# An adaLN block with a mixture of experts: TensorE's loop over expert tiles as straight code

## What was changed

The loop of four passes with six steps each becomes 24 steps of straight code, joined to the two that already stood behind it. The tile number is then a constant in each step: in the waits, in the address of the expert number, and in the choice of the buffer. The expert number that was loaded again at the start of each pass is now carried over from the step before. The other engines' programs and the data are as before.

```diff
-UNROLL = 6
...
-            with pe.Fori(0, (TILES - 5) // UNROLL) as i:
-                e = expert_of(i * UNROLL + 2)
-                for n in range(UNROLL):
-                    e = expert_step(i * UNROLL + (n + 2), n % 2, e)
-            j = 2 + (TILES - 5) // UNROLL * UNROLL
-            e = expert_of(j)
-            for j in range(j, TILES - 3):
+            e = expert_of(2)
+            for j in range(2, TILES - 3):
                 e = expert_step(j, j % 2, e)
```

## What the kernel has to compute

```python
shared_out = silu(g_s) * u_s @ shared_w_down.T
probs = softmax(x2 @ gate_w.T)
topk_vals, topk_idx = top_k(probs, 2)            # then normalised to a sum of 1
gu = einsum('th,eih->eti', x2, w_gate_up)
g, u = split(gu, 2, axis=-1)
act = silu(g) * u
out_e = einsum('eti,ehi->eth', act, w_down)
moe_out = einsum('eth,te->th', out_e, combine)   # combine: the two weights of each token
return moe_out + shared_out
```

## The kernel as it stood

| what | value |
|---|---|
| median of 3 runs | 779.49 us (778.58 to 780.8) |
| profiled execution, its own time | 779.6 us |
| span of the profile | 778.0 us |
| PE busy | 706.8 us, 91% |
| DVE busy | 518.7 us, 67% |
| ACT busy | 364.8 us, 47% |
| mean granted TensorE clock | 0.957 of full speed |

### Its profile

The page is one execution under the profiler, slowest core; times in us unless marked ns, Lnnn a source line. Parts: engine busy times, 40 slices in busy tenths (PEclk is TensorE's granted clock), DMA queues, the critical chain, the costliest instruction groups (busy, mean ns, idle before and its releaser), DMA issues.

```text
span 778.0 us, 11172 instructions
## 1 busy us (share of the span) xinstructions
PE 706.8 (91%) x3173; PEld 290.7 (37%) x3174; DVE 518.7 (67%) x1042; ACT 364.8 (47%) x466; POOL 119.7 (15%) x118
## 2 busy tenths in 40 slices
PE   3996877999999999999999999995899999999993
PEld 2442352222222222222222222142564456676641
DVE  5682888888888888888888886049523134444335
ACT  2670305666766666666666667802420023333311
POOL 4000505000101001010010100125305200000055
PEclk9998898999999999999999999999669999999997
DMA  8658115310212402124024240052203325445255
GB/s 323 263 123 141 41 37 174 143 35 23 76 50 80 160 22 75 49 74 165 22 75 150 66 166 25 32 213 85 108 1 135 116 88 149 148 136 160 96 159 191
DMA packets 42426, 85.07 MB, mean 109 GB/s; under 512 B 9312, under 2 KB 19424, under 8 KB 40736
## 3 DMA queue, kind: packets, MB, share of 16 engines
q1 hardware_dynamic: 31744, 49.59, 21.0%
q0 software_dynamic: 6192, 27.00, 9.8%
q10 hardware_dynamic: 4464, 8.13, 2.8%
HBM read 53.71 MB, written 30.80 MB: 109 GB/s over the span
## 4 chain that ended last, share of the span: by engine, by line
PE 70%; DVE 12%; DMA 6%; issue 5%; ACT 3%; POOL 3%; SPq 1%; DVEq 0%; POOLq 0%; ACTq 0%
PE ps L1115 20%; PE ps L1271 14%; PE ps L1234 14%; PE ps L1256 13%; DVE mxh L866 6%; PE ps L1434 3%; DMA sgu_sb<-in_wqkv 2%; POOL wgu_sb L536 2%; PE ps L1408 2%; DMA r<-q_parts_d 1%; PE ps L1428 1%; DVE tmp L959 1%; ACT rx L631 1%; DMA r<-inv_d 1%; DMA wgu_sb<-moe_d,pos 1%
## 5 line engine op out<-in xcount | busy, mean ns | idle before, releaser
L866 DVE TENSOR_REDUCE mxh<-ps 128x1 f32<-128x512 f32 x512 | 319.7, 683 | 58.5 <-PE ps L1234 53.4
L631 ACT ACTIVATE rx<-ps 128x1024 f32<-128x1024 f32 x256 | 249.3, 1021 | 123.5 <-PE ps L1256 122.5
L1234 PE MATMUL ps<-r 96*128 (+1 forms) x512 | 172.8, 390 | 19.4 <-DVE mxh L866 13.1
L1256 PE MATMUL ps<-r 99*128 99x512 bf16 x512 | 154.3, 384 | 2.2 <-issue 1.5
L1271 PE MATMUL ps<-rx,r 128*32 128x512 f32 x1024 | 136.4, 605 | 0.7 <-ACT rx L631 0.7
L1234 PEld LDWEIGHTS ps<-r 96*128 96x128 bf16 x512 | 49.8, 97 | 136.1 <-DVE mxh L866 84.8
L1115 PE MATMUL ps<-r,sgu_sb 128*128 128x512 f32 x208 | 98.3, 633 | 2.0 <-ACT r L658 2.0
L1256 PEld LDWEIGHTS ps<-r 99*128 (+1 forms) x512 | 39.0, 97 | 128.4 <-ACT rx L631 58.9
L480 POOL TENSOR_TENSOR r<-r (+1 forms) x16 | 20.2, 1262 | 358.0 <-DMA r<-inv_d 358.0
L1058 DVE TENSOR_SCALAR r<-ps,mcol 128x128 f32<-128x128 f32 x124 | 42.2, 403 | 32.9 <-PE ps L1408 32.9
L1115 PEld LDWEIGHTS ps<-r,sgu_sb 128*128 128x128 f32 x208 | 42.2, 206 | 53.8 <-issue 51.2
(11 more groups left out here) (182 smaller groups left out, 500.0 us busy)
## 6 DMA issues: line engine op xcount, KB each, us to landing
r<-rows_d SPq DMA_DIRECT2D x31, 256.0 KB, 2.8
moe_d<-r ACTq DMA_DIRECT2D x31, 256.0 KB, 2.1
rows_d<-c_bc POOLq DMA_DIRECT2D x3, 2560.0 KB, 11.6
wgu_sb<-in_wmod SPq DMA_DIRECT2D x1, 4096.0 KB, 26.1
o_d<-r SPq DMA_DIRECT2D x16, 256.0 KB, 2.2
r<-in_wd SPq DMA_DIRECT2D x1, 4096.0 KB, 13.2
q_parts_d<-wgu_sb SPq DMA_DIRECT2D x16, 192.0 KB, 2.8
r<-q_parts_d SPq DMA_DIRECT2D x16, 192.0 KB, 3.4
```

What stands on the lines that cost most here:

```text
L631: nc.scalar.activation(probs[:, (2 * s + i) % 4, :], ps[:, 2 * i:2 * i + 2, :].rearrange("p b n -> p (b n)"), ACT.Exp, scale=DH ** -0.5).t ...
L866: V.reduce_max(mxh[:, half, u:u + 1], bank, AX).then_inc(max_read, 1)
L1234: T.matmul(bank, q_ring[0:KROWS, par, half, hd, (t % 4) * P:(t % 4 + 1) * P], keys(g, 0, KROWS, kh * HALF, HALF), start=True, stop=True).t ...
L1256: last = T.matmul(ps[:, 2 * i + j, :], keys(g, 0, AROWS, kt * P, P), q_ring[0:AROWS, par, half, 2 * i + j, :], start=True, stop=True)
```

## Measured

The edit saved 1.1% of the run time.

The changed kernel takes 770.53 us (median of 8 runs, 768.11 to 772.77), the kernel before, beside it, 779.17 us (8 runs, 775.23 to 781.78). The ratio is 0.9889, 95% interval 0.9863 to 0.9915. That is a gain of 8.6 us, and by the interval of 6.6 to 10.7 us.

A forecast was written before the change was run, and what follows sets the result against it. The prediction took TensorE's instruction stream to set the pace in the expert stage. Straight steps of 3.27 us save 7.1 us over 24 tiles; half a microsecond kept back leaves 6.6 us less, so 772.9 us, range 771.5 to 776.5.

The forecast's parts named there:

- TensorE's own instruction stream sets the pace of the expert tiles: Expert stage: TensorE's matmuls follow each other, other engines' work fits beside them, so time taken off its stream shortens the kernel.
- 24 tiles would come out half a microsecond above 24 times 3.27 us: Looped tiles as straight code: 78.5 us, 7.1 us less; half a microsecond kept for longer steps leaves 6.6 us less.
- a pass end is the branch and a number that is read anew and waited for: Loop pass ends: issue time of 1.02, 0.97 and 0.89 us, read as the branch with the expert number loaded anew.
- 0.17 us before every other tile was register work for waits: Inside a loop pass: 0.17 us of issue before every other tile, read as register work for waits; straight code has constants.
- fetching the longer stream might give it all back, 782 us: Straight stretch: some five new instruction blocks each stall TensorE about two microseconds, giving 782 us; slower by over 0.3%: chance 0.05.

The follow-up runs named there:

- the second comparison: The changed kernel run once more, unaltered, against the kernel before: 772.03 us (6 runs), ratio 0.9915 (0.9893 to 0.9938).

## Review

### Why the prediction was right in its mechanism and wrong in its range

**That TensorE's own instruction stream sets the pace of the expert tiles: right.** With the loop written out, the stretch of 26 tiles (from the end of the product ahead of tile 2 to the start of tile 28) took 86.17 and 85.97 us in two profiles, against 92.51 and 92.76 us before. The other engines, with their loops unchanged, kept up, and the time behind the stretch stayed at 48 us. This is the main cause of the measured gain: 6.3 to 6.8 us of idle and exposed weight loads in TensorE's stream are gone. Both measured gains, 8.6 us (6.6 to 10.7) and in the second comparison 6.6 us (4.8 to 8.3), hold such an amount.

**That 24 tiles would come out half a microsecond above 24 times 3.27 us: right.** That is 79.0 us; measured were 79.41 and 79.05 us in two profiles. Two tiles that were straight code already gave the duration of a straight step in the profile of before, and the step nearly kept it. The reason given for the half microsecond, a product that reaches its transpose only just in time, isn't shown: the gaps left at three tiles in the first profile, 0.37 us in all, are issue time and no wait for another engine.

**That a pass end is the branch and a number that is read anew and waited for: right, and the larger part is the reading.** The straight kernel with the expert number read again at the four places, and nothing else, had gaps of 0.54 to 0.65 us there, and its stretch took 88.21 us, 2.1 us above the straight ones. The gap at a pass end was 0.97 to 1.03 us, and 0.89 us at the last, where the loop is left and the branch isn't taken. The branch has a row of its own. These are the three operations of the loop's control and the reading in the kernel before, on TensorE's sequencer (PEldq), which also does branches and register work (line, operation, count, shortest, median and longest in ns, first and last start):

```profile
L1464 PEldq FUSED_REGOPS  x4: 68/68/68, 635.8 to 699.9; - x4
L1464 PEldq ALU_OP  x4: 32/32/32, 656.7 to 721.0; - x4
L1464 PEldq COMPARE_BRANCH  x4: 76/208/209, 656.8 to 721.1; - x4
...
L1412 PEldq TENSOR_LOAD <-tile_ei x41: 298/330/1077, 620.4 to 735.9; - x41
```

The branch took 0.21 us going back and 0.08 us leaving, so that being taken costs 0.13 us, and the whole control of a pass that goes back has 0.31 us. In each step of the straight code the number is read a tile ahead, behind a product of 0.86 us, and no gap shows. The Trainium skill, in "DMA: Bandwidth & Descriptors", section "Latency and other measured facts", gives a floor of about 600 ns for a `tensor_load`. The trace doesn't agree: the operation has that name here, and the shortest took 298 ns. The gaps of 0.54 to 0.65 us hold a whole reading, in which a register operation of 0.15 us and a check of 0.02 us follow the load.

**That 0.17 us before every other tile was register work for waits: right in that it is register work; that it is the waits isn't shown.** The straight kernel with a register plus a constant in place of each tile number, and no loop, had gaps of 0.10 to 0.23 us at even tiles only, and its stretch took 89.98 us, 3.9 us above the straight ones, of which 0.8 us is one reading at its start. A loop of a single pass, in which the numbers are constants, had no such gaps (86.54 us). The tile number enters the waits and also the address of the number that is read, and the run brought both back. The line of the reading has one register operation more for each of the 24 tiles of the loop, in the kernel before (first line) and none more in the changed one (second):

```profile
L1412 PEldq FUSED_REGOPS  x65: 42/151/165, 621.0 to 736.3; - x65
L1411 PEldq FUSED_REGOPS  x37: 151/151/165, 617.7 to 726.6; - x37
```

That is 65 for 41 readings, against 37 for 37. These sums stand ahead of the readings at even and at odd tiles alike, so they don't tell why only the even ones are late. The one sum that even tiles alone have, a count for the wait of the transposes of the rows, stands behind the transpose that is late.

**How it adds up.** By two profiles of each kernel the stretch lost 92.64 - 86.07 = 6.57 us. The four readings account for about 2.1 us, and the register work of the 12 even tiles of the loop, at 0.24 to 0.26 us, for 2.9 to 3.2 us. Some 1.2 to 1.5 us are left for the control of the loop, 0.3 to 0.4 us a pass end. That last figure is by subtraction, and the 0.31 us of the control's own rows bear it out. The frame of a loop that never goes back cost next to nothing: with one pass of 24 tiles the stretch took 86.54 us, 0.47 us above the straight ones, and one reading more is in that.

**That fetching the longer stream might give it all back, 782 us: it didn't happen.** The forecast had some five new blocks of about two microseconds each. The queue that brings instructions moved 19 packets instead of 16, 0.31 MB instead of 0.26, and the page of the changed kernel shows it:

```profile
q8 instruction: 19, 0.31, 0.2%
```

In the whole stretch TensorE was idle for 0.53 us. The gaps of the chain that remain in it, 0.20, 0.07 and 0.10 us at tiles 12, 18 and 26, and 0.17 us at its start, are all that a fetch could have cost TensorE there. The Trainium skill, in "Runtime: NRT & Kernel Launch", section "Instruction fetch mechanics", says that crossing from one block of code to the next is mostly hidden in straight code, and these gaps agree. It says also that a taken branch out of the code that is held stalls the engine for a fetch. With a branch of 0.21 us no such stall shows here; whether the start of the loop was still held, no run tells.

**The range, 771.5 to 776.5 us: wrong, and this is the step that failed.** The sum took 6.6 us off 779.49 us, the median of three executions, and let everything else stand still: the work outside the expert tiles, and the spread of such a median, stood in it at nothing, without a reason. The range's lower end left 0.9 us below what straight steps alone would give (779.49 - 7.1 = 772.4 us). That was too little. In the first profiles of the two kernels the spans differ by 9.4 us, and 3.25 us of that lie ahead of the stretch. Single executions of the unchanged kernel ran from 775.19 to 781.78 us, and the time goes with the granted TensorE clock. The first median of the changed kernel, 770.53 us, is 1 us below the range; the second, 772.03 us, is in it and 0.9 us from the forecast of 772.9 us. Which of the two came first was chance.

Executions with the same mean granted clock show what the change is worth without most of that spread (the clocks that several executions of both kernels had; medians in us, in brackets how many; the first eight of the kernel before have no clock on record):

| mean granted clock | kernel before | changed kernel | difference |
|---|---|---|---|
| 0.957 | 779.75 (7) | 773.09 (2) | 6.7 |
| 0.959 | 778.77 (16) | 772.03 (4) | 6.7 |
| 0.961 | 777.57 (14) | 771.48 (4) | 6.1 |
| 0.963 | 775.81 (4) | 768.77 (4) | 7.0 |

So the change is worth 6.1 to 7.0 us, as the stretch and the forecast have it, and what the measured 8.6 us have beyond that fits the draw of executions. Over all 55 executions of the unchanged kernel and all 14 of the changed one, not all taken side by side, the medians are 778.06 and 771.48 us: the first eight of the one were 1.1 us slower than that, and the first eight of the other 1.0 us faster.

**What stays open.** Why the small gaps stand at even tiles only, and whether the straight code also shortens the work ahead of it, by some tenths of a microsecond. In the first two profiles 3.25 us lay there, most of it where the granted clock was 0.68 before and 0.81 after. A second profile of the unchanged kernel started the stretch 1.8 us earlier than the first, which is spread. The mean granted clock is 0.960 in both kernels, over 47 executions and over 14, and at equal clock the gain is that of the stretch; both speak against an effect of microseconds. One thing speaks for it: the first group of matmuls of that stage took 12.09 to 12.42 us in the three profiles of straight kernels with constants and 14.12 to 14.15 us in the five others. But this grouping was made after the fact, and the kernel with one pass of 24 tiles, whose stream is nearly the straight one, is among the five. The three are also the profiles with the highest mean clock, 0.961 to 0.963, and 23 of the 47 executions of the unchanged kernel had 0.961 or more. I have no mechanism for an effect, and 8 profiles don't exclude spread.

### What to carry to other kernels

A loop on the engine that sets the pace costs more than its branch: look at the profile's "issue" rows, at the pass ends and inside the pass, and at what the first steps behind the loop take as straight code, which is the time to expect. Numbers that the engine reads from the chip should be read a step ahead, and never again where the register still holds them; each reading in the open cost 0.6 us here. When a gain is forecast from one stretch of a profile, the stretch gives the middle of the range, and the spread of whole executions has to be added to its width. Comparing executions of the same granted clock takes most of that spread out.

### What the runs showed of the hardware

- Waits and addresses that are formed from a register delayed TensorE by 0.24 to 0.26 us a pair of tiles, 0.10 to 0.23 us as a gap and the rest in longer transposes behind it. With constants three such gaps stood in the whole stretch, of at most 0.20 us.
- Leaving a loop left a gap nearly as long as going back, 0.84 to 0.89 against 0.97 to 1.03 us, as most of it is a reading. The branch itself took 0.08 us leaving and 0.21 us going back.
- A number that TensorE reads from the chip took 0.30 us at the shortest (TENSOR_LOAD), and 0.54 to 0.65 us of gap as a whole reading.
- After a stage paced by VectorE, in which TensorE was busy for 15.7 of 25.7 us, the granted clock was low, a mix of the levels 1.2 and 2.4 GHz. How low differed between profiles: the stage behind it took 16.51 us at 0.81 and 18.77 us at 0.68.
